# A sixteen-sample attention and clustering kernel: the engines' loop unrolled, and five further edits of waits and order

### Which function is being tuned?

```python
# layer 0: attention, 12 heads of 32, 1024 tokens
qkv = einsum('bnc,oc->bno', gn(x), qkv_w)            # q, k, v
attn = softmax(einsum('bhnd,bhmd->bhnm', q, k) * SCALE)
x = x + einsum('bnc,oc->bno', einsum('bhnm,bhmd->bhnd', attn, v), proj_w) + proj_b
# layer 1: clustering, 8 heads of 48, the image folded 2 x 2 (four quads of 256 tokens), 4 x 4 centres in each
f, v = conv1x1(gn(x), Wf) + bf, conv1x1(gn(x), Wv) + bv
sim = sigmoid(beta + alpha * cos(centres(f), f))     # 16 centres by 256 tokens
sim = sim * one_hot(argmax over centres)
agg = (sim @ v + pooled v) / (sim.sum(-1) + 1)
x = x + conv1x1(sim.T @ agg, Wp) + bp
```

### Which lines change?

The loop is written out: every engine gets 14 full windows one after the other. In the prelude the constants, the first sample's three parts and the three parts of `wqkv` have semaphores of their own, the other weights are issued after `wqkv` has landed, the bias product (`bT`, `bw`) moves behind three value tiles, and value and key tiles are woven between the maxima. In eight steps of the first window and ten of the last, VectorE makes the second of the two additions. The two running sums have a semaphore each. The residual is stored and reloaded in two halves, the first in the window's third group. The tail gets its own order (`tail_work`, and the steps in the lists of the other engines).

```diff
--- before.py
+++ after.py
+TAIL_AT = 20
...
+def tail_work(S):
+
+    out = [("proj", i) for i in range(6) if i + 2 == S]
+    fixed = {1: ("den 5",), 9: ("hs1 0",), 12: ("hs2 0",), 14: ("fa 0", "fb 0", "fc 0", "cenT 0", "vc 0"), 15: ("cn 0", "nrm 0"),
+             17: ("v 0", "cb 0"), 18: ("v 1",), 19: ("num 0",)}
+    out += [(x.split()[0], int(x.split()[1])) for x in fixed.get(S, ())]
+    for q in range(1, QUADS + 1):
+        n = TAIL_AT + 6 * q
+        work = {n - 4: (("fa", q), ("fb", q), ("fc", q)), n - 3: (("agg", q - 1), ("sT", q - 1), ("nrm", q)),
+                n - 2: (("aT", q - 1), ("num", q)), n - 1: (("v", 2 * q), ("v", 2 * q + 1)),
+                n: (("MT", q - 1), ("outa", q - 1), ("outb", q - 1))}
+        out += [x for x in work.get(S, ()) if x[1] < QUADS or x[0] == "v" and x[1] < 2 * QUADS]
+    return out
...
+    if kind == "tail":
+        return [tail_work(S) for S in range(SPAN)]
...
-PRE_WORK = ([("bT", 0), ("bw", 0), ("gs1", 0), ("gs2", 0), ("qk", 0), ("qk", 1), ("qk", 2)] + [("v8", t) for t in range(4)]
-            + [("qk", 3)] + [("v8", t) for t in range(4, 8)] + [("max", m) for m in range(32)] + [("nm", 0)]
-            + [("max", m) for m in range(4 * (STEPS - MAX1))] + [("qk", 4), ("qk", 5), ("qk", 6)])
+def woven(kind, items, other, every):
+
+    out, other = [], list(other)
+    for n, i in enumerate(items):
+        out.append((kind, i))
+        if n % every == every - 1 and other:
+            out.append(other.pop(0))
+    return out + other
+
+
+
+PRE_WORK = ([("gs1", 0), ("gs2", 0), ("qk", 0), ("qk", 1), ("qk", 2)] + [("v8", t) for t in range(3)] + [("bT", 0), ("bw", 0)]
+            + woven("max", range(24), [("v8", t) for t in range(3, 8)], 4) + [("qk", 3)]
+            + woven("max", range(24, 32), [("qk", 4), ("qk", 5)], 4) + [("nm", 0)]
+            + [("max", m) for m in range(4 * (STEPS - MAX1))] + [("qk", 6)])
...
+VECTOR_ADDS = {"first": (11, 14, 23, 26, 28, 34, 42, 43), "last": (21, 27, 29, 37, 39, 43, 44, 45, 46, 47)}
...
+    for S in range(1, SPAN):
+        if vector_adds(kind, S - 1):
+            at[S].append(("sum", S - 1))
...
-            at[n + 2] += [("sim", (q, i)) for i in range(3)]
-            at[n + 3] += [("sim", (q, i)) for i in range(3, 6)]
+            at[TAIL_AT + 1 + 6 * q if kind == "tail" else n + 2] += [("sim", (q, i)) for i in range(3)]
+            at[TAIL_AT + 1 + 6 * q if kind == "tail" else n + 3] += [("sim", (q, i)) for i in range(3, 6)]
...
-        at[13].append(("pooled", 0))
+        at[14 if kind == "tail" else 13].append(("pooled", 0))
         for q, n in enumerate(NUM_AT):
-            at[n + 1].append(("sim_exp", q))
+            at[TAIL_AT + 6 * q - (q > 0) if kind == "tail" else n + 1].append(("sim_exp", q))
...
-            at[n - (6 if q == 1 else 5)] += [("xn1", (q, k)) for k in range(KC)]
+            at[(13, 21, 27, 33)[q] if kind == "tail" else n - (6 if q == 1 else 5)] += [("xn1", (q, k)) for k in range(KC)]
...
-            at[n - 1].append(("rn", q))
+            at[(16, 24, 30, 36)[q] if kind == "tail" else n - 1].append(("rn", q))
...
-                sp.dma_start(xr[:, k, :], x[0, k * P:k * P + P, :]).then_inc(r_in, 16)
-            sp.dma_start(cst[:, :], consts).then_inc(const_in, 16)
-            for t, src in ((wqkv, qkv_t), (wproj, proj_t), (wf, wf_t), (wv, wv_t), (wp, wp_t)):
+                sp.dma_start(xr[:, k, :], x[0, k * P:k * P + P, :]).then_inc(first_in[k], 16)
+            sp.dma_start(cst[:, :], consts).then_inc(cst_in, 16)
+            for k in range(KC):
+                sp.dma_start(wqkv[:, k, :], qkv_t[k * P:k * P + P, :]).then_inc(wqkv_in, 16)
+            sp.wait_ge(wqkv_in, 16 * KC)
+            for t, src in ((wp, wp_t), (wproj, proj_t), (wf, wf_t), (wv, wv_t)):
...
+            def exchange(win, now, before, half):
+
+                r = slice(512 * half, 512 * half + 512)
+                if win.second:
+                    sp.wait_ge(freed_dve, win.freed(win.number(("outb", 2 * half + 1)))[1])
+                    for k in range(KC):
+                        sp.dma_start(y[before, k * P:k * P + P, r], xr[:, k, r]).then_inc(y_out[half], 16)
+                    sp.wait_ge(y_out[half], win.count1(48, 48))
+                if win.attends:
+                    for k in range(KC):
+                        sp.dma_start(xr[:, k, r], x[now, k * P:k * P + P, r]).then_inc(r_in[half], 16)
...
+                    if g == 2:
+                        exchange(win, now, before, 0)
...
-                if win.second:
-                    sp.wait_ge(freed_dve, win.freed(win.number(("outb", 3)))[1])
-                    for k in range(KC):
-                        sp.dma_start(y[before, k * P:k * P + P, :], xr[:, k, :]).then_inc(y_out, 16)
-                    sp.wait_ge(y_out, win.count1(48, 48))
-                if win.attends:
-                    for k in range(KC):
-                        sp.dma_start(xr[:, k, :], x[now, k * P:k * P + P, :]).then_inc(r_in, 16)
-
-            window(Window("first"), 0, None, 1)
-            with sp.Fori(0, LOOPS) as it:
-                at = [sp.snap(it * 2 + d) for d in range(4)]
-                for j in range(2):
-                    window(Window("full", it=it, j=j), *(bass.ds(at[j + d], 1) for d in (1, 0, 2)))
+                exchange(win, now, before, 1)
+
+            window(Window("first", 0), 0, None, 1)
+            for w in range(1, SAMPLES - 1):
+                window(Window("full", w), w, w - 1, w + 1)
             window(Window("last", SAMPLES - 1), SAMPLES - 1, SAMPLES - 2, None)
...
-            pe.wait_ge(const_in, 16 * 18)
-            pe.wait_ge(const_done, 1)
+            pe.wait_ge(cst_in, 16)
...
                 if kind == "bT":
+                    pe.wait_ge(const_in, 16 * 16)
+                    pe.wait_ge(const_done, 1)
...
-                        pe.wait_ge(sum_done, win.count(84, 14 * H - (84 if a == 5 else 0)))
+                        for p in range(2):
+                            pe.wait_ge(sum_done[p], win.count(42, 7 * H - (42 if a == 5 else 0)))
...
-                    act.wait_ge(sum_done, win.count(84, sums(R + 1 if R % 8 == 0 else R, h // 2)))
+                    act.wait_ge(sum_done[h // 2], win.count(42, sums(R + 1 if R % 8 == 0 else R)))
...
-            dve.wait_ge(const_in, 16 * 18)
-            link(v.tensor_scalar(cols[:, 9:11], cols[:, 9:11], -1.0, None, ALU.mult))
-
-            v.tensor_tensor(agg, agg, mask_hm, ALU.mult).then_inc(const_done, 1)
-
-
-            dve.wait_ge(r_in, 16 * KC)
             for k in range(KC):
+                dve.wait_ge(first_in[k], 16)
...
+                    dve.wait_ge(const_in, 16 * 16)
+                    link(v.tensor_scalar(cols[:, 9:11], cols[:, 9:11], -1.0, None, ALU.mult))
+                    v.tensor_tensor(agg, agg, mask_hm, ALU.mult).then_inc(const_done, 1)
...
-                        if a == 0:
-                            dve.wait_ge(r_in, win.count(48, 48))
+                        if oc == 0:
+                            dve.wait_ge(r_in[half], win.count(48, 0))
...
+                    elif kind == "sum":
+                        dve.wait_ge(exp_done, win.count(192, 4 * a + 4))
+                        dve.wait_ge(sum_done[1], win.count(42, sums(a - 1)))
+                        v.tensor_tensor(psums[:, 1, :], psums[:, 1, :], prob[:, (2 * a + 1) % 6, :],
+                                        ALU.add).then_inc(sum_done[1], 1)
...
-                        for p in range(2):
+                        for p in range(1 if vector_adds(win.kind, S) else 2):
```

More of the change, by code:

```diff
@@ L88, in window_work @@
         maxima = []
-        if kind != "tail" and not (kind == "last" and g == 2 and s >= MAX0):
+        if not (kind == "last" and g == 2 and s >= MAX0):
             first = 4 * (s + 3 if s < MAX0 else s - MAX0 if s < MAX1 else s - MAX1)
             maxima = [("max", first + i) for i in range(4)]
-        others = attention_work(g, s, kind) if kind != "tail" else [("den", 5)] if S == 1 else []
+        others = attention_work(g, s, kind)
         if kind != "first":
@@ L107, with sums, vector_adds @@
          for kind, flat in FLAT.items()}
-CHAIN_FULL = 40
+def sums(S):
+    return 7 * (S // 8) + S % 8
+VECTOR_ADDS = {"first": (11, 14, 23, 26, 28, 34, 42, 43), "last": (21, 27, 29, 37, 39, 43, 44, 45, 46, 47)}
+def vector_adds(kind, S):
+    return S in VECTOR_ADDS.get(kind, ())
 def vector_extras(kind):
@@ L162, in pool_extras, with __init__ @@
         for q, n in enumerate(NUM_AT):
-            at[n - 1].append(("rn", q))
+            at[(16, 24, 30, 36)[q] if kind == "tail" else n - 1].append(("rn", q))
     return at
[L167 to L174, removed]
 class Window:
-    def __init__(self, kind, w=0, it=None, j=0):
-        self.kind, self.w, self.it, self.j = kind, w, it, j
-        self.parity = w if it is None else 1 + j
+    def __init__(self, kind, w):
+        self.kind, self.w = kind, w
         self.attends, self.second = kind != "tail", kind != "first"
```

(76 more changed lines are left out.)

### What does the profiler show before the change?

One profiled execution on the slowest core, in us unless ns is written; L12 is line 12 of the kernel. 1 busy time (PEld: TensorE's weight loads), 2 busy tenths in 40 slices (PEclk: granted clock), 3 DMA queues, 4 the chain that ended last, 5 costly groups with the idle time before them and its releaser, 6 DMA issues.

```text
span 4959.5 us, 84135 instructions
## 1 busy us (share of the span) xinstructions
PE 4780.1 (96%) x22265; PEld 2685.5 (54%) x22265; DVE 3297.1 (66%) x5735; ACT 2434.4 (49%) x4967; POOL 3512.8 (71%) x1556
## 2 busy tenths in 40 slices
PE   7999999999999999999999999999999999999987
PEld 3445555555555555555555555555555555555545
DVE  4767676676766667666676666666676676766753
ACT  1545445454554545445454454544545454454552
POOL 1887777677776777677777677777777676777781
PEclk8999999999999999999999999999999999999998
DMA  3221131211212121122211212112121221222100
GB/s 97 55 71 42 27 84 35 71 36 48 67 32 71 35 75 47 31 66 53 63 45 27 79 41 70 37 46 65 35 71 35 67 53 33 65 49 57 33 26 13
DMA packets 118526, 254.82 MB, mean 51 GB/s; under 512 B 35201, under 2 KB 39937, under 8 KB 118017
## 3 DMA queue, kind: packets, MB, share of 16 engines
q1 hardware_dynamic: 118016, 248.88, 19.3%
HBM read 71.01 MB, written 25.17 MB: 19 GB/s over the span
## 4 chain that ended last, share of the span: by engine, by line
PE 85%; DVE 5%; issue 4%; ACT 3%; SPq 1%; POOL 1%; DMA 0%; ACTq 0%; DVEq 0%; POOLq 0%
PE bank L460 14%; PE bank L678 13%; PE bank L663 13%; PE bank L467 10%; PE bank L473 6%; PE bank L614 5%; PE bank L592 5%; PE bank L620 4%; PE bank L650 2%; DVE mx L920 2%; PE bank L638 2%; PE bank L625 2%; PE bank L570 1%; PE bank L654 1%; PE bank L632 1%
## 5 line engine op out<-in xcount | busy, mean ns | idle before, releaser
L1222 POOL TENSOR_TENSOR psums<-psums,prob 128x1024 f32<-128x1024 f32 x1152 | 2716.6, 2382 | 466.8 <-ACT prob L835 459.0
L920 DVE TENSOR_REDUCE mx<-bank 128x1 f32<-128x512 f32 x3072 | 1983.1, 676 | 679.6 <-PE bank L460 641.5
L835 ACT ACTIVATE prob<-bank 128x512 f32<-128x512 f32 x3072 | 1619.6, 602 | 609.1 <-PE bank L663 545.0
L663 PE MATMUL bank<-qs,ks 98*128 98x512 f32 x3072 | 1374.3, 448 | 35.4 <-ACT prob L835 26.8
L460 PE MATMUL bank<-ks,qs 96*128 96x512 f32 x3072 | 1378.7, 451 | 27.6 <-DVE mx L920 21.4
L1222 POOL TENSOR_TENSOR psums<-prob 128x1024 f32<-128x1024 f32 x192 | 454.1, 2387 | 796.6 <-PE bank L570 713.1
L678 PE MATMUL bank<-prob,vt 128*32 128x512 f32 x6144 | 828.3, 611 | 0.0
L460 PEld LDWEIGHTS bank<-ks,qs 96*128 96x128 f32 x3072 | 590.9, 192 | 399.0 <-issue 141.8
L663 PEld LDWEIGHTS bank<-qs,ks 98*128 98x128 f32 x3072 | 586.3, 191 | 309.0 <-ACT prob L835 103.7
L467 PE MATMUL bank<-xn,wqkv 128*128 128x512 f32 x1152 | 542.4, 608 | 4.6 <-ACT xn L723 3.9
L1106 DVE RECIPROCAL rden<-rden 128x128 f32<-128x128 f32 x384 | 361.3, 942 | 19.9 <-ACT rden L769 19.0
(11 more groups left out here) (116 smaller groups left out, 3808.0 us busy)
## 6 DMA issues: line engine op xcount, KB each, us to landing
ks<-kst SPq DMA_DIRECT2D x576, 128.0 KB, 2.3
qs<-qst SPq DMA_DIRECT2D x1152, 64.0 KB, 2.0
xc<-x SPq DMA_DIRECT2D x75, 512.0 KB, 3.5
xr<-x SPq DMA_DIRECT2D x51, 512.0 KB, 4.5
y<-xr SPq DMA_DIRECT2D x48, 512.0 KB, 3.6
qs<-nmp SPq DMA_DIRECT2D x192, 8.0 KB, 1.8
wqkv<-qkv_t SPq DMA_DIRECT2D x1, 1728.0 KB, 10.1
cst<-consts SPq DMA_DIRECT2D x1, 604.5 KB, 6.3
```

What stands on the lines that cost most here:

```text
L663: mm(score[(4 * S + h) % 3][:, :], ks[0:KROWS, win.ks(g), h, kb * P:kb * P + P], qs[0:KROWS, (2 * g + half) % 3, h, :], start=True, stop=T ...
L835: nc.scalar.activation(prob[:, (2 * S + h // 2) % 6, (h % 2) * 512:(h % 2) * 512 + 512], score[(4 * S + h) % 3][:, :], ACT.Exp, scale=SCAL ...
L920: return v.tensor_reduce(mx[:, half, i, m % 2:m % 2 + 1], out[:, :], AX.X, ALU.max)
L1222: nc.gpsimd.tensor_tensor(psums[:, p, :], so_far, prob[:, (2 * S + p) % 6, :], ALU.add).then_inc(sum_done, 1)
```

### How long did it take before?

| what | value |
|---|---|
| median of three runs | 4961.91 us (4960.56 to 4962.98) |
| the profiled execution | 4961.32 us, span 4959.5 us, mean granted clock 0.985 |
| TensorE busy | 4780.1 us (96%) |
| GpSimd busy | 3512.8 us (71%) |
| VectorE busy | 3297.1 us (66%) |
| ScalarE busy | 2434.4 us (49%) |
| GpSimd's running sums (L1222) | 2716.6 us in 1152 additions, 2382 ns each, and 454.1 us in 192 more |
| chain that ended last | TensorE 85%, VectorE 5%, issue 4%, ScalarE 3% |

### What did the forecast say?

TensorE was taken to set the time mid-program, so only stretches where it stands still or is clocked lower could pay. Terms 54 + 17 + 8 + 12 + 4 = 95 us gave 4867 us, between 4832 and 4905.

### Did it help?

Faster: a run takes 1.6% less time than it did.

The kernel after takes 4881.42 us (median of four runs, 4879.96 to 4886.39) against 4962.44 us: 81.0 us less, ratio 0.9838 with a 95% interval of 0.9821 to 0.9855. Its profiled execution is the longest of the four, 4886.39 us with a span of 4884.5 us at a mean granted clock of 0.991, so the traces differ by 75.0 us. The other three executions took 4879.96 to 4881.69 us, so some 5 us of the losses that this trace shows may be its own.

A forecast was written before the change was run, and what follows sets the result against it.

The forecast's parts named there:

- loop: Full windows: one back edge costs about 9 us in idle time and lost clock; removing six saves 54 us.
- first sample: Second part of the first window, GpSimd busy 116.4 of 132 us: moving eight sums to VectorE saves perhaps 8 us.
- tail: End of the program: the last sample's new order saves 4 us, since most of its chain stays.
- start: Program start: own waits bring statistics about 10 us earlier, weaving maxima with value tiles some more; 17 us saved.
- last window: 4800 to 4841 us: ten moved sums remove most of the 11.90 us wait for the last sums; 12 us saved.
- The way to the other side: Straight code is fetched late too: 14 unrolled windows pay about 9 us each, total 4993 us; slower given 0.04.

### Why was the prediction right in direction, and which of its terms were off?

The forecast was 95 us less, 4867 us; measured were 81.0 us less, 4881.42 us. The main cause of the gain is the loop's removal: with the loop written out on all engines and nothing else changed the kernel takes 4917.11 us, 44.9 us less than before, and its 14 full windows take 4178.2 us, the same as with the whole change (4180.0).

That the total came within 14 us is in part luck. In the traces three terms (loop, first sample, tail) were together 30 us too large, and two (start, last window) 10 us too small.

**The loop: right mechanism, term too large.** The forecast put six back edges (jumps from the loop's end to its start) at 9 us each, 54 us, reading ScalarE's 6.8 us of idle "issue" at an edge as code fetched after a jump. Measured were 42.7 us between the two traces and 44.9 us alone. A loop with two edges in place of six, four windows in its body, took 4939.05 us; the two runs together price an edge at 5.3 to 6.1 us and the counting in registers at 0.6 to 1.0 us for each looped window. Read directly, by pairs of windows around an edge, an edge costs 5.2 us in that loop and in the kernel before 6.2 us in the mean, and the counting 0.3 to 0.5 us. The term that was off is the price of one edge: it came from the dearest of the six (6.2 us of idle in 60, clock 0.91), although a second edge read beside it showed less (4.6 us, 0.94). For the edge that was read, 9 us is right (9.1); the cheapest cost 3.3. ScalarE's idle stretch at the edge that was read was 6.8 us, and 5.1 in the mean of the six. The windows behind the six edges shrank by 8.3, 5.1, 2.7, 3.9, 5.4 and 3.6 us.

That an edge costs this time is shown; that it goes into waiting for code is read from the trace: 11 packets of the instruction queues in the 20 us around an edge, 2 at the same place in straight code, and ScalarE at rest meanwhile with nothing else to wait for that the profile shows. The Trainium skill says this in "Runtime: NRT & Kernel Launch", section "Instruction fetch mechanics": fetching ahead is sequential, and a taken branch to a page that isn't held stalls until the page is fetched. The traces here agree; the page gives no price. Whether the residual's transfers, which run at the same moment, make the fetch longer was not tried. They alone stall nothing: with the loop gone and the same transfers at the same place TensorE was busy 59.38 of 60 us.

**The way to the other side did not come.** It was feared that straight code is fetched late in every window, at 9 us each, which would have made the kernel slower (4993 us). TensorE idles 3.3 to 3.5 us in each of the 14 written-out windows, less than in any looped window of before (3.8 to 8.7).

**The start: 17 us forecast, 21.8 measured.** Right mechanism, term too small. Loads with their own waits, and the bias product's later place, bring 15.2 us: with the prelude's maxima and value tiles in the order of before, the first score came at 89.4 us, against 104.6 before and 82.8 after. Weaving brings the other 6.6 in the start, at a clock of 0.96 in place of 0.87 there, not by less idle time; the first window was 4.7 us longer with it.

**The first sample: 8 us less forecast, 3.8 us more measured.** The step that failed is the one from GpSimd's high busy share (116.4 of 132 us in the window's second part) to a gain: it took VectorE's time as free, and it did not ask who TensorE waited for. In the whole first window of before TensorE waited 4.2 us for the sums and 8.9 us for VectorE's maxima. With all sums back on GpSimd the first window is not longer but 7.0 us shorter, with nearly the same idle time on TensorE (16.7 against 17.1 us) and a clock of 0.97 in place of 0.94. What moved is the wait: 0.6 us for sums and 10.6 for maxima with the moved sums, 3.5 and 8.5 without. Why the clock was lower was not tried, and windows of one and the same program differ by 2 us here (222.9 to 225.0), so the loss is less sure than the missing gain. The sum that VectorE takes over lasts a median 2504 ns, as long as on GpSimd (2384 in the mean): the only one with no GpSimd instruction beside it lasted 1211 ns, the longest 4534. Of the 18 moved sums (eight here, ten in the last window) 16 began while a GpSimd instruction ran, and each ended 1.08 to 1.09 us behind one. The one of 4.37 us began inside one GpSimd instruction, went through the whole of the next, and ended 1.08 us behind it. GpSimd pays too: six of its additions began while a VectorE sum ran and took 3.09 to 3.31 us in place of 2.36. The Trainium skill's "SBUF — State Buffer", section "Who interferes with whom", says that a VectorE instruction with two SBUF inputs contends with a GpSimd instruction that reads SBUF; these durations agree.

**The last window: 12 us forecast, 17.6 measured.** Right mechanism: the last wait for the sums fell from 11.90 to 5.45 us, and without the moved sums the window takes 290.9 us in place of 271.4. Here GpSimd was the one that TensorE waited for and seven of the ten moved sums fall in its last eleven steps, where VectorE has no maxima left, so a sum of the same cost does pay. The term left out the clock: it stood at 0.96 over the window before and at 0.99 after, with 13.5 us of TensorE's idle time in place of 26.2.

**The tail: 4 us less forecast, 3.3 us more measured.** With the tail's old order put back it took 116.4 us, with the new one 121.5. The step that failed is to credit an order by its chain alone: TensorE's idle time in the tail hardly changed (22.7 us before, 22.4 after), and over the stretch of the last quad's 23 matmuls the clock was 0.54, so that they took 11.86 us in place of 6.97. How much of this loss belongs to the order is open: a second trace with the new order shows 10.02 us, the two traced executions lay 5.0 and 4.2 us above the medians of their kernels, and whether the longer wait ahead of these matmuls (3.7 us in place of 2.4) brings the drop was not tried. What did shorten the tail is its end, where the residual's store is halved: in the old order, from the last matmul's end to the end of the program, 4.8 us in place of 6.6.

The orders of start and tail cancel: with both put back the kernel takes 4881.01 us. What carries the 81 us is the loop (about 45), the waits of the start (about 15) and the sums of the last window (about 18).

### What carries over to other kernels?

A loop whose body is long still pays at its back edge when all engines jump together. Look there for an engine that idles with "issue" while instruction packets land, multiply by the edges actually taken, and price an edge by several of them, not by the worst. Moving work from a busy engine to a second one pays only where the busy one is waited for: check who TensorE waits for and how long, since ending a wait of 4.2 us does not by itself return 8, and whether the two engines slow each other while they run together.

### What did the runs show of the hardware that had not been expected?

- Counting in registers is cheap: 0.3 to 1.0 us, by the way it is worked out, for a window of about 300 us, although the looped program executes 84135 instructions where the written-out one has 66017.
- A 128 x 1024 f32 addition of two SBUF tiles takes 1.2 us on VectorE alone and up to 4.5 us beside GpSimd's additions. It goes both ways: where the two overlap, one ends nearly its own length behind the other, VectorE's 1.08 to 1.09 us behind (16 cases) and GpSimd's 2.20 to 2.25 us (6 cases, 3.09 to 3.31 us long in place of 2.36).
- An order can cost or gain through the granted clock with nearly the same idle time: in single traces of the two orders the start's idle time is the same (23.6 us) and its length differs by 6.6 us, the tail's by 1.4 and 5.1.
